# AdaLN block with two Mamba-2 layers on one core: modulated rows made in the first layer's loop instead of in a pass of their own

## The chip, the cores and the metric

One Trainium2 chip, one of its cores. The metric is the device time of one launch in microseconds (us). TensorE (PE) multiplies; VectorE (DVE), ScalarE (ACT) and GpSimd (POOL) do elementwise work; SyncE (SP) issues all the DMAs of this kernel. Each engine works through its own queue in order, and the queues are tied together by semaphores only: `x.wait_ge(s, n)` holds engine x, and everything queued behind it, until semaphore s has reached n.

## The reference

8 sequences of 1024 tokens, 512 wide, float32. `c` is 8x512 and `wmod` 512x3072.

```
mod = silu(c) @ wmod                      # 8 x 6 x 512: sa, ca, ga, sb, cb, gb
ga, gb = sign * max(|.|, 0.25)
h  = layernorm(x) * (1 + ca) + sa         # "modulated rows"; ca, sa are one row per sequence
r  = h
for two layers: r = r + mamba2(layernorm(r) * ln_w + ln_b)
x  = x + ga * r
h  = layernorm(x) * (1 + cb) + sb
x  = x + gb * channel_mix(h)              # RWKV channel mix
```

mamba2: one projection 512 -> 2320 (z, x, B, C, dt), a causal convolution of four taps, silu, a scan of the state space in chunks of 64 tokens, an addition of D*x, the gate silu(z), an RMS norm, and a projection 1024 -> 512. The modulated rows have two readers: the layer norm of layer 0, and layer 0's residual.

## The kernel before

Four stages follow each other, each a block of five engine programs with a barrier at its end: `prologue`, `mamba_layer` for layer 0, `mamba_layer` for layer 1, `channel_mix`.

`prologue` makes the six terms of `mod` and then streams all 8192 rows of `x` through SBUF, 1024 at a time in four buffers: SP loads them (L141), DVE takes mean and variance (L238, L243), POOL makes 1/std (L303 to L309), ACT normalises (L216), DVE multiplies by 1 + ca, which TensorE has spread over 128 partitions in PSUM (L250), POOL adds sa (L316), and SP stores them to `h0` in DRAM (L147). Beside this it stores the terms (`mod_dram`) and four of them turned into columns (`cols_dram`) for `channel_mix`.

`mamba_layer` works through the rows in blocks of 256 tokens (two tiles of 128), four blocks a sequence, 32 blocks a layer. The weights are loaded piece by piece into `stage` and split into a high and a low part (`split_high` on ACT, `split_low` on DVE); each float32 product is three matmuls of parts. Before the loop the first block is taken as far as its projections, and the second as far as its turned rows. The loop `body(b, s, n1, n2)` then handles three blocks at once: the scan, gate and output product of block (b, s), the projections and convolution of the next block `nxt`, and the layer norm and turn of the next but one, `nxt2`. The order within a body is written out by hand for every engine:

- SP: `load(nxt2)` fills `hn` (256 rows); then both 128-row halves of the residual into `res[:, 0]` and `res[:, 1]` (L488), each after its own earlier store; then, after each `finish`, its store (L492).
- DVE: `x_read` (L1017, L1023), `matrices` (L1038, L1041), `steps` (L962 to L970), `y_read` (L1053), `matrices`, `taps(nxt, 0)` (L1006), `y_read`, the same for the second pair of chunks, `low_g(b,s,0)` (L1058), `row_stats(nxt2)` (L936 to L941), `sum_parts` (L979 to L983), `taps(nxt, 1)`, `y_read`, `matrices(b,s,1,1)`, `stationary_sums` (L992), `normalise(nxt2)` (L946), `mean_square` (L1064), `y_read`, `finish(b,s,0)` (L1072), `taps` 2 and 3, `low_g(b,s,1)`, `taps` 4, `split_u`, `finish(b,s,1)`.
- POOL: `moving` and `skip_term` twice (L1169, L1180), `gate(b,s,0)` (L1189), `squares(b,s,0)` (L1198), `inv_std(nxt2)` (L1159, L1161), `moving(nxt, 0)` and `(nxt, 1)`, `inv_rms` (L1204), `gate(b,s,1)`, `squares`, `inv_rms`.
- ACT: among others `decays` (L812), `new_state` (L805), `conv_in` (L747 to L763), `high_g` (L819), `square_g` (L824).
- TensorE: `front` (L546 to L554), `exponents` (L570), `states` (L584), `outputs` (L596), the nine parts of the next block's projection between them (L508), after six of them the output product of the first half, after all nine the turn of nxt2 (L522) and the output product of the second half, which waits for `low_g(b,s,1)`.

Of the kernel before, what the change touches and what calls it, by code (L numbers as in the profile page):

```python
# [90 lines left out]
def prologue(nc, sems, x, h, cT, wmod, cst, mod_dram, cols_dram, nseq):  # L91

    NT = 8
    T = NT * P
    BUF = 4
    PART = 4
    with ExitStack() as ctx:
# [24 lines left out]
        s_mag, s_sgn, s_post, s_turned, s_cols = sem("mag"), sem("sgn"), sem("post"), sem("turned"), sem("cols")
        s_kept = sem("mod_kept")
        s_spread, s_shift = sem("spread"), sem("shift")
        s_load = [sem(f"load{k}") for k in range(BUF)]
        s_store = [sem(f"store{k}") for k in range(BUF)]
        s_bn, s_mv, s_var, s_rstd, s_off, s_offset = (
            sem("bn"), sem("mv"), sem("var"), sem("rstd"), sem("off"), sem("offset"))
        s_norm, s_mul, s_add = sem("norm"), sem("mul"), sem("add")
        block = ctx.enter_context(nc.Block())  # L130
        ident = small[:, 0:P]

        @block.sync
        def _(sp):
            def part(b, k):
                return bass.ds(b * T + k * PART * P, PART * P)

            def load(b):
                sp.wait_ge(s_store[b % BUF], 16 * (NT // PART) * (b // BUF))
                for k in range(NT // PART):  # L140
                    sp.dma_start(rows[:, b % BUF, k * PART:(k + 1) * PART, :],  # L141
                                 x[part(b, k), :].rearrange("(t p) d -> p t d", p=P)).then_inc(s_load[b % BUF], 16)

            def store(b):
                for k in range(NT // PART):
                    sp.wait_ge(s_add, NT * b + (k + 1) * PART)
                    sp.dma_start(h[part(b, k), :].rearrange("(t p) d -> p t d", p=P),  # L147
                                 rows[:, b % BUF, k * PART:(k + 1) * PART, :]).then_inc(s_store[b % BUF], 16)

            sp.dma_start(c_sb[:], cT).then_inc(s_c, 16)  # L150
            sp.dma_start(w_sb[:, :, 0:2 * DM], wmod[:, :, 0:2 * DM]).then_inc(s_w2, 16)
            load(0)
            sp.dma_start(small[:], cst[:, K_ID:NCST]).then_inc(s_id, 16)
            load(1)
            sp.dma_start(w_sb[:, :, 2 * DM:], wmod[:, :, 2 * DM:]).then_inc(s_w4, 16)
            load(2)
            load(3)
            for b in range(nseq):
                store(b)
                if b + BUF < nseq:  # L160
                    load(b + BUF)
                if b == 3:
                    sp.wait_ge(s_first, 2)
                    sp.wait_ge(s_post, 3)
                    sp.dma_start(mod_dram.rearrange("b (s d) -> b s d", s=6), mod_sb[:]).then_inc(s_kept, 16)
                    sp.wait_ge(s_cols, 1)
                    sp.dma_start(cols_dram.rearrange("b p k -> p b k"), cols_sb[:]).then_inc(s_kept, 16)
            sp.wait_ge(s_kept, 32)
            for k in range(BUF):
                sp.wait_ge(s_store[k], 16 * (NT // PART) * (nseq // BUF))  # L170

        @block.tensor
        def _(pe):
            def product(n):
                for k in range(KD):
# [1603 lines left out]
```

## Time and profile before

| | us |
|---|---|
| median of 3 runs | 4292.68 (4286.71 to 4296.34) |
| profiled execution | 4291.67 |
| its span, first to last instruction | 4289.9 |
| PE busy | 4005.1 (93%) |
| DVE busy | 3466.4 (81%) |
| ACT busy | 2900.8 (68%) |
| POOL busy | 2026.7 (47%) |

By the page's 40 slices of 107 us, PE is busy for 90% or more in all slices of the two layers but those where a layer begins (slices 1, 2 and 18), at the full granted clock; in the first two it is busy for 50 and 40%. `channel_mix` begins near 3626 us. A busy engine is not yet the one that sets the time: the rows below show who ends which wait.

### The profile page before, as it was taken

The numbers are of one execution on the slowest core, as the hardware profiler recorded it, in microseconds if no ns is written. First come the engines' busy times: TensorE is split into PE (matmuls) and PEld (weight loads), VectorE is DVE, ScalarE is ACT, GpSimd is POOL, SyncE is SP. The second block draws the span as 40 slices with busy tenths as digits, with TensorE's granted clock in tenths as the row PEclk, the third lists the DMA queues.
The fourth block names the chain that finished last, engine by engine and source line by source line (L and its number), as shares of the span: only waits on it lengthen the run. The fifth ranks groups of instructions, "written<-read, shape, count | busy, mean of one in ns | idle before, by whom it ended". The sixth has DMA issues, their size and how long they took to land. (4 is left out here: it accounts for less than half of the span.)

```text
span 4289.9 us, 100194 instructions
## 1 busy us (share of the span) xinstructions
PE 4005.1 (93%) x38872; PEld 3598.8 (84%) x38872; DVE 3466.4 (81%) x5227; ACT 2900.8 (68%) x4898; POOL 2026.7 (47%) x1572
## 2 busy tenths in 40 slices
PE   5499999999999999959999999999999996699999
PEld 1499989999999999958999999999999995577777
DVE  8588888888888888867888888888888885566664
ACT  4577767777777777746777777777777773666664
POOL 7344444444444444423444444444444443566664
PEclk6699999999999999989999999999999998899999
DMA  8400000000000000020000000000110002222220
GB/s 326 142 31 31 31 31 31 31 31 31 31 31 31 31 31 33 26 96 26 31 31 33 31 31 31 31 31 31 34 38 32 31 26 80 87 96 96 82 85 32
DMA packets 115764, 220.03 MB, mean 51 GB/s; under 512 B 10792, under 2 KB 20520, under 8 KB 114472
## 3 DMA queue, kind: packets, MB, share of 16 engines
q1 hardware_dynamic: 115376, 214.25, 14.1%
q8 instruction: 318, 5.21, 0.5%
q14 instruction: 70, 0.57, 0.0%
HBM read 146.97 MB, written 67.24 MB: 50 GB/s over the span
## 5 line engine op out<-in xcount | busy, mean ns | idle before, releaser
L508 PE MATMUL l_ring<-l_u_hi,l_wi_lo 128*128 128x256 f32 x4608 | 1317.4, 286 | 37.2 <-ACT l_zs L789 16.7
L508 PE MATMUL l_ring<-l_u_lo,l_wi_hi 128*128 128x256 f32 x4608 | 1295.6, 281 | 0.0
L508 PE MATMUL l_ring<-l_u_hi,l_wi_hi 128*128 128x256 f32 x4608 | 1295.3, 281 | 0.0
L1006 DVE SCALAR_TENSOR_TENSOR l_xc<-l_raw,l_prm,l_xc 128x256 f32<-128x256 f32 x1536 | 958.5, 668 | 96.3 <-ACT l_xc L763 78.1
L508 PEld LDWEIGHTS l_ring<-l_u_hi,l_wi_lo 128*128 128x128 f32 x4608 | 872.6, 189 | 63.3 <-issue 36.3
L508 PEld LDWEIGHTS l_ring<-l_u_lo,l_wi_hi 128*128 128x128 f32 x4608 | 873.2, 190 | 11.6
L1198 POOL TENSOR_TENSOR l_g<-l_g 128x512 f32<-128x512 f32 (+2 forms) x384 | 355.6, 926 | 1095.6 <-ACT l_g L824 1075.6
L508 PEld LDWEIGHTS l_ring<-l_u_hi,l_wi_hi 128*128 128x128 f32 x4608 | 873.0, 189 | 0.0
L1169 POOL TENSOR_TENSOR l_rhs<-l_cum,l_small 32x1024 fp32r<-32x1024 f32 x256 | 497.6, 1952 | 169.8 <-PE l_wide L570 121.2
L1189 POOL TENSOR_TENSOR l_g<-l_g,l_zs 128x1024 f32<-128x1024 f32 x128 | 306.0, 2390 | 450.4 <-DVE l_g L1053 448.9
L508 PE MATMUL l_ring<-l_wo_hi,l_g_lo 128*128 128x512 f32 x1024 | 414.6, 405 | 19.1 <-DVE l_g_lo L1058 11.3
L508 PE MATMUL l_ring<-l_wo_hi,l_g_hi 128*128 128x512 f32 x1024 | 405.6, 396 | 0.0
L508 PE MATMUL l_ring<-l_wo_lo,l_g_hi 128*128 128x512 f32 x1024 | 404.4, 395 | 0.0
L1023 DVE TENSOR_TENSOR l_xs<-l_wide,l_dt_t 64x1024 f32<-64x1024 f32 x256 | 312.9, 1222 | 77.5 <-PE l_wide L554 62.5
L805 ACT COPY l_xs<-l_wide 64x512 f32<-64x512 f32 x480 | 279.2, 582 | 140.3 <-PE l_wide L584 135.7
L812 ACT ACTIVATE l_e<-l_wide 128x1024 f32<-128x1024 f32 x256 | 261.5, 1022 | 138.7 <-PE l_wide L570 137.4
L1041 DVE TENSOR_TENSOR l_e<-l_e,l_ps_m 128x1024 f32<-128x1024 f32 x256 | 312.5, 1221 | 8.8
L1038 DVE TENSOR_TENSOR l_e<-l_e,l_ps_m 128x1024 f32<-128x1024 f32 x256 | 312.0, 1219 | 5.3 <-ACT l_e L812 0.7
L584 PE MATMUL l_wide<-l_xs,l_e 128*64 128x64 f32 x8192 | 296.9, 226 | 7.7 <-DVE l_e L1038 5.9
L584 PEld LDWEIGHTS l_wide<-l_xs,l_e 128*64 128x64 f32 x8192 | 261.7, 138 | 36.2 <-DVE l_e L1038 11.1
L763 ACT ACTIVATE l_xc<-l_raw,l_prm 128x256 f32<-128x256 f32 x512 | 280.3, 595 | 10.3 <-ACT l_raw L754 2.2
L596 PE MATMUL l_ps_y<-l_e,l_xs 128*64 128x64 f32 x8192 | 285.5, 223 | 0.3
(168 smaller groups left out, 8064.2 us busy)
## 6 DMA issues: line engine op xcount, KB each, us to landing
l_hn<-h_scratch SPq DMA_DIRECT2D x64, 512.0 KB, 3.8
l_res<-h_scratch SPq DMA_DIRECT2D x128, 256.0 KB, 3.7
h_scratch<-l_res SPq DMA_DIRECT2D x128, 256.0 KB, 2.1
m_rows<-in_x SPq DMA_DIRECT2D x16, 1024.0 KB, 9.4
h_scratch<-m_rows SPq DMA_DIRECT2D x16, 1024.0 KB, 7.3
f_x<-in_x SPq DMA_DIRECT2D x16, 1024.0 KB, 5.7
f_h<-h_scratch SPq DMA_DIRECT2D x16, 1024.0 KB, 7.9
out<-f_x SPq DMA_DIRECT2D x64, 256.0 KB, 2.0
```

The source lines that it names most:

```text
L508: last = nc.tensor.matmul(out, a, c, start=(k == 0), stop=(k == n - 1))
L584: last = nc.tensor.matmul(wide[r:r + NS, 1, k * NS:(k + 1) * NS], e2[:, h, :], xs[:, odd, h * NS:(h + 1) * NS], start=True, stop=True)
L596: last = nc.tensor.matmul(ps_y[r:r + NS, h // 2, :], xs[:, odd, h * NS:(h + 1) * NS], e[:, odd, h, :], start=True, stop=True)
L763: ins = nc.scalar.activation(acc_bc if c == 0 else xc[:, t0 - 1 + k, :], raw[:, (s + c) % 2, k, 0:TB], ACT.Identity, bias=prm_sb[:, bb:bb ...
L805: ins = nc.scalar.copy(out[:, a], wide[a * NS:(a + 1) * NS, 1, 512 * odd:512 * (odd + 1)] .rearrange("p (k n) -> p k n", n=NS))
L1006: ins = nc.vector.scalar_tensor_tensor(out=acc, in0=raw[:, (s + c) % 2, k, tap:tap + TB], scalar=prm_sb[:, w:w + 1], in1=acc, op0=ALU.mult ...
L1023: nc.vector.tensor_tensor(xs[rows, odd, :].rearrange("p (h n) -> p h n", n=NS), wide[rows, 0, :].rearrange("p (h n) -> p h n", n=NS), dt_t ...
L1038: nc.vector.tensor_tensor(e2[:], e[:, odd, :, CH - 1:CH].broadcast_to([P, NH, NS]), factor(CH), ALU.mult).then_inc(s_e2, 1)
L1041: nc.vector.tensor_tensor(e[:, odd], e[:, odd], factor(0), ALU.mult).then_inc(s_m, 1)
L1169: nc.gpsimd.tensor_tensor(rhs[0:32, c % 2], cum[0:32, s % 2, c * CH:(c + 1) * CH].unsqueeze(1) .broadcast_to([32, NH, CH]), const(K_DELTA, ...
L1189: nc.gpsimd.tensor_tensor(g[:, j], g[:, j], zs[:, s % 2, :, j * P:(j + 1) * P], ALU.mult).then_inc(s_gate, 1)
L1198: nc.gpsimd.tensor_tensor(g[:, j, 0:w], g[:, j, 0:w], g[:, j, w:2 * w], ALU.add).then_inc(s_sum, 1)
```

## The change

The streaming pass goes. `prologue` becomes `modulation`: six loads of `wmod`, six products, the terms (both gates first), the columns, and the two stores. Layer 0 reads `x` itself, and makes the modulated rows of a block where it lies in `hn`, two blocks ahead, before the layer norm that it had already:

- SP: `load` reads `x`; `load_row` broadcasts one 512-wide row of `mod_dram` over 128 partitions (256 KB). There is one buffer, `mod_row`, for the scale row and the shift row in turn: the scale row is loaded a block ahead, the shift row when the multiplications are done (s_mul). `keep` stores the modulated rows to `h0` for the residual.
- DVE: `raw_stats(nxt2)` after the first `matrices`; `row_stats(nxt2)` moves from behind `low_g(b,s,0)` to behind `taps(nxt, 1)` and now waits for the additions (s_add); `normalise` waits for `keep` as well.
- POOL: `raw_inv_std`, `raw_offset` ahead of `gate(b,s,0)`, `modulate` (two multiplications, two additions of 128x512) behind it; `inv_std(nxt2)` moves from ahead of `moving(nxt, 0)` to behind it.
- ACT: `raw_normalise(nxt2)` after `new_state(b,s,0,1)`.

In the opening of layer 0 blocks 0 and 1 go through the same steps; `raw_normalise(0,0)` stands ahead of the first weight split on ACT, `keep(0,0)` ahead of weight piece 5 on SP.

In both layers `res` becomes one half of 128 rows: the second half's load waits until the first half's store has landed. Layer 1 is otherwise as before, and `channel_mix` is not touched. The body runs with `n2` true in 30 of layer 0's 32 blocks.

```diff
+            for k, n in enumerate(order):
+                sp.dma_start(w_sb[:, n], wmod[:, :, n * DM:(n + 1) * DM]).then_inc(s_w[k], 16)
+                if k == 3:
+                    sp.dma_start(ident[:], cst[:, K_ID:K_ID + P]).then_inc(s_id, 16)
+            sp.wait_ge(s_term, 6)
+            sp.dma_start(mod_dram.rearrange("b (s d) -> b s d", s=6), mod_sb[:]).then_inc(s_kept, 16)
+            sp.wait_ge(s_cols, 1)
+            sp.dma_start(cols_dram.rearrange("b p k -> p b k"), cols_sb[:]).then_inc(s_kept, 16)
...
+        if first:
+            s_row, s_kept = sem("mod_row"), sem("row_kept")
+            s_xbn, s_xmv, s_xvar, s_xrstd = sem("x_bn"), sem("x_mv"), sem("x_var"), sem("x_rstd")
+            s_mul, s_add = sem("mod_mul"), sem("mod_add")
+            s_xoff, s_offset, s_xnorm = sem("x_off"), sem("x_offset"), sem("x_norm")
...
+            def load_row(b, term, out):
+                sp.dma_start(out, mod_dram[bass.ds(b, 1), term * DM:(term + 1) * DM].broadcast_to([P, DM])
+                             ).then_inc(s_row, 16)
+
+            def keep(b, s):
+                i = NB * b + s
+                kept = src[bass.ds(i * TB, TB), :]
+                sp.wait_ge(s_add, NPAIR * (i + 1))
+                sp.dma_start(kept.rearrange("(t p) d -> p t d", p=P), hn[:]
+                             ).then_inc(s_kept, 16)
+
             load(b0, 0)
+            if first:
+                load_row(0, 0, mod_row[:])
+                load_row(0, 1, first_shift)
             for n, (kind, k) in enumerate(pieces):
                 if n == 4:
                     sp.dma_start(e[:].rearrange("p a h t -> p (a h t)")[:, 0:K_ID], cst[:, 0:K_ID]).then_inc(s_shape, 16)
+                    if first:
+                        keep(0, 0)
                 if n == n_in:
                     load(b0, 1)
                 if n >= 4:
...
             def body(b, s, n1, n2):
                 i = NB * b + s
                 if n2:
                     load(*ahead(b, s, 2))
                 row = (i - NB * b0) * TB
-                for j in range(NPAIR):
-                    sp.wait_ge(s_store[j], 16 * i)
-                    sp.dma_start(res[:, j], src[bass.ds(row + j * P, P), :]
-                                 ).then_inc(s_res[j], 16)
-                for j in range(NPAIR):
-                    sp.wait_ge(s_out, NPAIR * i + j + 1)
-                    sp.dma_start(dst[bass.ds(row + j * P, P), :], res[:, j]).then_inc(s_store[j], 16)
+                sp.wait_ge(s_store[1], 16 * i)
+                sp.dma_start(res[:], src[bass.ds(row, P), :]).then_inc(s_res[0], 16)
+                if first and n2:
+                    nxt2, nxt3 = ahead(b, s, 2), ahead(b, s, 3)
+                    sp.wait_ge(s_mul, NPAIR * (i + 3))
+                    load_row(nxt2[0], 1, mod_row[:])
+                    keep(*nxt2)
+                    if not (isinstance(b, int) and b == nseq - 1 and s == NB - 3):
+                        load_row(nxt3[0], 0, mod_row[:])
+                sp.wait_ge(s_out, NPAIR * i + 1)
+                sp.dma_start(dst[bass.ds(row, P), :], res[:]).then_inc(s_store[0], 16)
+                sp.wait_ge(s_store[0], 16 * (i + 1))
+                sp.dma_start(res[:], src[bass.ds(row + P, P), :]).then_inc(s_res[1], 16)
+                sp.wait_ge(s_out, NPAIR * i + 2)
+                sp.dma_start(dst[bass.ds(row + P, P), :], res[:]).then_inc(s_store[1], 16)
 
             loop(sp, body)
             if not first:
...
+            def raw_normalise(b, s):
+                act.wait_ge(s_offset, NB * b + s + 1)
+                for t in range(NPAIR):
+                    nc.scalar.activation(hn[:, t, :], hn[:, t, :], ACT.Identity, bias=offset[:, t:t + 1],
+                                         scale=rstd[:, t:t + 1]).then_inc(s_xnorm, 1)
 
...
                 if n1:
                     z_read(*nxt, 1)
                 new_state(b, s, 0, 1)
+                if first and n2:
+                    raw_normalise(*ahead(b, s, 2))
                 decays(b, s, 1, 0)
                 if n1:
                     conv_in(*nxt, 1)
...
@@ -930,8 +833,12 @@
 
                 i = NB * b + s
                 m = NPAIR * i
-                dve.wait_ge(s_load, 16 * (i + 1))
-                dve.wait_ge(s_mv, m)
+                if first:
+                    dve.wait_ge(s_add, m + NPAIR)
+                    dve.wait_ge(s_xmv, m + NPAIR)
+                else:
+                    dve.wait_ge(s_load, 16 * (i + 1))
+                    dve.wait_ge(s_mv, m)
                 for t in range(NPAIR):
                     nc.vector.bn_stats(stats[:, t, :], hn[:, t, :]).then_inc(s_bn, 1)
                 dve.wait_ge(s_norm, m)
...
+            def raw_stats(b, s):
+
+                i = NB * b + s
+                m = NPAIR * i
+                dve.wait_ge(s_load, 16 * (i + 1))
+                dve.wait_ge(s_mv, m)
+                for t in range(NPAIR):
+                    nc.vector.bn_stats(stats[:, t, :], hn[:, t, :]).then_inc(s_xbn, 1)
+                dve.wait_ge(s_norm, m)
+                dve.wait_ge(s_xbn, m + NPAIR)
+                nc.vector.memset(spare, 0.0)
+                for t in range(NPAIR):
+                    nc.vector.bn_aggr(mv[:, t, :], stats[:, t, :]).then_inc(s_xmv, 1)
+
             def normalise(b, s):
+                if first:
+                    dve.wait_ge(s_kept, 16 * (NB * b + s + 1))
                 dve.wait_ge(s_rstd, NB * b + s + 1)
                 for t in range(NPAIR):
                     nc.vector.tensor_scalar(hn[:, t, :], hn[:, t, :], mv[:, t, 0:1], rstd[:, t:t + 1],
...
                 dve.wait_ge(s_res[j], 16 * (NB * b + s + 1))
-                nc.vector.scalar_tensor_tensor(out=res[:, j, :], in0=ring[:, bank(s, USE_O[j]), :], scalar=rr,
-                                               in1=res[:, j, :], op0=ALU.mult, op1=ALU.add
+                nc.vector.scalar_tensor_tensor(out=res[:], in0=ring[:, bank(s, USE_O[j]), :], scalar=rr,
+                                               in1=res[:], op0=ALU.mult, op1=ALU.add
                                                ).then_inc(s_out, 1)
...
             def body(b, s, n1, n2):
                 nxt, nxt2 = ahead(b, s, 1), ahead(b, s, 2)
                 x_read(b, s, 0)
                 matrices(b, s, 0, 0)
+                if first and n2:
+                    raw_stats(*nxt2)
                 if n1:
                     steps(*nxt)
                 y_read(b, s, 0, 0)
                 x_read(b, s, 1)
                 matrices(b, s, 1, 0)
                 low_g(b, s, 0)
-                if n2:
+                if n2 and not first:
                     row_stats(*nxt2)
                 if n1:
                     sum_parts(*nxt)
                     taps(*nxt, 1)
+                if n2 and first:
+                    row_stats(*nxt2)
                 y_read(b, s, 1, 0)
                 matrices(b, s, 1, 1)
...
+            def raw_inv_std(b, s):
+                m = NB * b + s
+                pool.wait_ge(s_xmv, NPAIR * (m + 1))
+                pool.wait_ge(s_norm, NPAIR * m)
+                nc.gpsimd.tensor_tensor(rstd, mv[:, :, 1], const(K_EPS, 2), ALU.add).then_inc(s_xvar, 1)
+                pool.wait_ge(s_xvar, m + 1)
+                nc.gpsimd.tensor_tensor(rstd, rstd, const(K_HALF, 2), ALU.pow).then_inc(s_xrstd, 1)
+
+            def raw_offset(b, s):
+                m = NB * b + s
+                pool.wait_ge(s_xrstd, m + 1)
+                nc.gpsimd.tensor_tensor(offset, mv[:, :, 0], rstd, ALU.mult).then_inc(s_xoff, 1)
+                pool.wait_ge(s_xoff, m + 1)
+                nc.gpsimd.tensor_tensor(offset, offset, const(K_MINUS, 1).broadcast_to([P, NPAIR]), ALU.mult
+                                        ).then_inc(s_offset, 1)
+
+            def modulate(b, s, scale_row, shift_row, rows):
+
+                m = NB * b + s
+                scale_loaded, shift_loaded = rows
+                pool.wait_ge(s_row, scale_loaded)
+                for t in range(NPAIR):
+                    pool.wait_ge(s_xnorm, NPAIR * m + t + 1)
+                    nc.gpsimd.tensor_tensor(hn[:, t, :], hn[:, t, :], scale_row, ALU.mult).then_inc(s_mul, 1)
+                pool.wait_ge(s_row, shift_loaded)
+                for t in range(NPAIR):
+                    pool.wait_ge(s_mul, NPAIR * m + t + 1)
+                    nc.gpsimd.tensor_tensor(hn[:, t, :], hn[:, t, :], shift_row, ALU.add).then_inc(s_add, 1)
...
                 moving(b, s, 3)
                 skip_term(b, s, 1)
+                if first and n2:
+                    raw_inv_std(*nxt2)
+                    raw_offset(*nxt2)
                 gate(b, s, 0)
+                if first and n2:
+                    i = NB * b + s
+                    modulate(*nxt2, mod_row[:], mod_row[:], (32 * (i + 1), 32 * (i + 1) + 16))
                 squares(b, s, 0)
-                if n2:
+                if n2 and not first:
                     inv_std(*nxt2)
                 if n1:
                     moving(*nxt, 0)
+                if n2 and first:
+                    inv_std(*nxt2)
+                if n1:
                     moving(*nxt, 1)
                 inv_rms(b, s, 0)
                 gate(b, s, 1)
```

## Rows read from the trace of the kernel before

**Rows 1.** Busy times of a stretch: from:to, its length, then busy us (instructions) per engine.
```profile
300.00:1000.00 700.00, 693.16 (x7437) 641.02 (x7436) 608.53 (x916) 504.42 (x858) 320.49 (x241) 1.00 0.09 32
```

**Rows 2.** Timeline of PE, one block: start, us, engine, line, operation, tiles, count.
```profile
516.71 0.71 PE L546 MATMUL l_ps_m<-l_cti,l_bti 64*128 64x128 f32 x4
...
562.09 1.03 PE L522 MATMUL l_wide<-l_small,l_hn 128*128 128x128 f32 x8
563.23 0.48 PE L508 MATMUL l_ring<-l_wo_hi,l_g_lo 128*128 128x512 f32 x1
...
569.12 0.37 PE L546 MATMUL l_ps_m<-l_cti,l_bti 64*128 64x128 f32 x1
```

**Rows 3.** Busy times of the tight stretch: PE, PEld, DVE, ACT, POOL.
```profile
540.64:563.09 22.45, 22.45 (x260) 20.88 (x259) 21.92 (x38) 14.12 (x27) 10.73 (x9) 1.00 0.04 13
```

**Rows 4.** Timeline of DVE in that block.
```profile
540.64 1.23 DVE L1058 TENSOR_TENSOR l_g_lo<-l_g,l_g_hi 128x1024 fp32r<-128x1024 f32 x1 [1.31 <-ACT l_g_hi L819]
...
548.53 0.68 DVE L1053 TENSOR_TENSOR l_g<-l_g,l_ps_y 128x512 f32<-128x512 f32 x1
...
550.38 1.22 DVE L1041 TENSOR_TENSOR l_e<-l_e,l_ps_m 128x1024 f32<-128x1024 f32 x1
...
554.26 0.75 DVE L1072 SCALAR_TENSOR_TENSOR l_res<-l_ring,l_columns,l_res 128x512 f32<-128x512 f32 x1
...
561.87 1.22 DVE L1058 TENSOR_TENSOR l_g_lo<-l_g,l_g_hi 128x1024 fp32r<-128x1024 f32 x1
```

**Rows 5.** Line L1006 between 300 and 1700: duration ns min/median/max.
```profile
L1006 DVE SCALAR_TENSOR_TENSOR l_xc<-l_raw,l_prm,l_xc x630: 470/484/2174, 301.7 to 1674.4; 128x256 f32<-128x256 f32 x158
```

**Rows 6.** Timeline: DVE and POOL at the same time, old pass and layer 0.
```profile
63.97 2.66 POOL L316 TENSOR_TENSOR m_rows<-m_rows,m_shift 128x512 f32<-128x512 f32 x2
65.44 1.47 DVE L265 TENSOR_SCALAR m_mag<-m_mod 8x512 f32<-8x512 f32 x1
...
525.03 1.78 DVE L962 SCALAR_TENSOR_TENSOR l_dt<-l_dtxy 128x256 f32<-128x256 f32 x1 [0.79 <-ACT l_dtxy L735]
...
544.20 1.33 POOL L1198 TENSOR_TENSOR l_g<-l_g 128x512 f32<-128x512 f32 x1 [8.50 <-ACT l_g L824]
544.30 1.52 DVE L1006 SCALAR_TENSOR_TENSOR l_xc<-l_raw,l_prm,l_xc 128x256 f32<-128x256 f32 x1
```

**Rows 7.** Timeline of POOL in that block.
```profile
533.32 2.39 POOL L1189 TENSOR_TENSOR l_g<-l_g,l_zs 128x1024 f32<-128x1024 f32 x1 [6.79 <-DVE l_g L1053]
...
548.24 3.99 POOL L1169 TENSOR_TENSOR l_rhs<-l_cum,l_small 32x1024 fp32r<-32x1024 f32 x2
```

**Rows 8.** Timeline of ACT, old pass and that block.
```profile
23.85 5.75 ACT L216 ACTIVATE m_rows<-m_rows,m_offset,m_rstd 128x512 f32<-128x512 f32 x8 [21.23 <-POOL m_offset L309]
...
534.72 1.03 ACT L812 ACTIVATE l_e<-l_wide 128x1024 f32<-128x1024 f32 x1 [1.94 <-PE l_wide L570]
```

**Rows 9.** Timeline of the old pass and of layer 0's opening.
```profile
9.28 9.66 PE L176 MATMUL m_ps<-m_w,m_sc 128*8 128x512 f32 x16 [9.28 <-DMA m_w<-in_wmod]
...
30.34 16.25 PE L176 MATMUL m_ps<-m_w,m_sc 128*8 128x512 f32 x32 [0.69 <-DMA m_w<-in_wmod]
...
133.34 0.36 SPq L457 DMA_DIRECT2D l_small<-in_cst  x1
...
173.52 1.28 DVE L936 BATCH_NORM_STATS2 l_stats<-l_hn 128x6 f32<-128x512 f32 x2
...
177.19 2.71 DVE L1006 SCALAR_TENSOR_TENSOR l_xc<-l_raw,l_prm,l_xc 128x256 f32<-128x256 f32 x6
```

**Rows 10.** The page's DMA issues: tiles, count, KB each, median us to landing.
```profile
l_hn<-h_scratch SPq DMA_DIRECT2D x64, 512.0 KB, 3.8
...
h_scratch<-l_res SPq DMA_DIRECT2D x128, 256.0 KB, 2.1
...
f_gates<-mod_scratch SPq DMA_DIRECT2D x16, 256.0 KB, 7.0
```

**Rows 11.** Row load of channel_mix at 3918.2, alone in its queue.
```profile
DMA to landing us min/median/max: 3.6/3.6/3.6
```

More of the change, by code:

```diff
@@ L122, in prologue @@
[L122 to L129, printed above, removed]
+        ps = ctx.enter_context(nc.psum_tensor("m_ps", [P, 6, DM], F32))
@@ L130, in prologue @@
+        ps_t = ctx.enter_context(nc.psum_tensor("m_ps_t", [P, DM], F32))
+        s_c, s_id, s_silu, s_kept = sem("c_loaded"), sem("id"), sem("silu"), sem("mod_kept")
+        s_w = [sem(f"w{k}") for k in range(6)]
+        s_mod, s_term, s_turned, s_cols = sem("mod"), sem("term"), sem("turned"), sem("cols")
+        s_raw, s_mag, s_sgn = sem("gate_raw"), sem("mag"), sem("sgn")
         block = ctx.enter_context(nc.Block())
-        ident = small[:, 0:P]
         @block.sync
         def _(sp):
[L135 to L148, printed above, removed]
-            sp.dma_start(c_sb[:], cT).then_inc(s_c, 16)
[L151 to L167, printed above, removed]
@@ L210, in _ @@
+            last.then_inc(s_turned, 1)
         @block.scalar
         def _(act):
-            def normalise(b):
-                act.wait_ge(s_offset, b + 1)
-                for t in range(NT):
-                    row = rows[:, b % BUF, t, :]
-                    nc.scalar.activation(row, row, ACT.Identity, bias=offset[:, b % 2, t:t + 1],
-                                         scale=rstd[:, b % 2, t:t + 1]).then_inc(s_norm, 1)
-            def keep_shift(b):
-                act.wait_ge(s_spread, b + 1)
-                act.wait_ge(s_add, max(NT * (b - 1), 0))
-                nc.scalar.copy(shift[:, b % 2, :], ps[:, b % 2, :]).then_inc(s_shift, 1)
@@ L882, in _ @@
             conv_in(b0, 0, 2, 2)
+            if first:
+                raw_normalise(0, 1)
             silu_x(b0, 0, 1)
@@ L1225, in _ @@
             pool.wait_ge(s_prm, 16 * (layer + 1))
+            if first:
+                raw_inv_std(0, 0)
+                raw_offset(0, 0)
+                modulate(0, 0, mod_row[:], first_shift, (32, 32))
             inv_std(b0, 0)
@@ L1229, in _ @@
             moving(b0, 0, 1)
+            if first:
+                raw_inv_std(0, 1)
+                raw_offset(0, 1)
+                modulate(0, 1, mod_row[:], first_shift, (32, 32))
             inv_std(b0, 1)
```

206 lines of the change are left out of this document (59 added, 147 removed).

## The prediction

> **What bounds the kernel now.** I began with the busy times by stage [rows 1]: in the steady layers TensorE is busy for 693.16 of 700 us at full clock, so whatever is added costs only where TensorE is made to wait for it. TensorE's timeline then gives one block, from one start of `front(b,s,0)` to the next: 569.12 - 516.71 = 52.41 us [rows 2].
>
> VectorE (DVE) comes next. From the start of `low_g(b,s,0)` at 540.64 to the end of `low_g(b,s,1)` at 561.87 + 1.22 = 563.09 it works for 21.92 of 22.45 us [rows 3, 4]. ScalarE sets the start (g_hi, after 1.31 us of idle), and the second output product of TensorE waits for the end: it begins at 563.23, the turn ahead of it ends at 562.09 + 1.03 = 563.12 [rows 2]. So this stretch, "the tight stretch" below, has about 0.1 us to spare, and DVE has room only outside it.
>
> The third thing is GpSimd (POOL). It is idle more than half of the time, but it isn't free to DVE. A conv tap (L1006) takes 484 ns as a median and up to 2174 [rows 5]. The tap that starts at 544.30, 0.1 us into a square sum of POOL of 1.33 us, takes 1.52 and ends 0.29 after it. L962, which has a tap's size, takes 1.78. In the old pass a tensor_scalar of 512 columns takes 1.47 beside POOL's 128x512 additions [rows 6]. So some operations of DVE are held to the end of POOL's instruction, about 0.28 us past it. Those that read PSUM aren't: L1041 over 1024 columns takes 1.22 us while POOL runs L1169 from 548.24 to 552.23 [rows 4, 7].
>
> **The streaming pass** ends at 133.34, when SP issues layer 0's first load [rows 9]. What is left is six products, each of eight matmuls, behind six loads of 1 MB. 2 MB had landed by 9.28, some 3 us a MB, so the pieces come at 6.2, 9.3 and on to 21. The first 16 matmuls took 9.66 us and 32 in a row 16.25, so another 16 add 6.6: 48 take 22.9 and end at 29.1, not held by the loads. Then the last term, eight transposes (1.03 for eight of 128 columns [rows 2]) and a copy, some 2 us, and two stores into HBM, the last in 1024 pieces of 32 bytes. No row has their landing; the ends are 2.1 and 7.0 us [rows 10], I take 4.5. The layer begins at 36 (34 to 39): 97 us are gone.
>
> **Layer 0's fill** gets longer, since its two first blocks go through a second chain. For block 1, `norm_all` now takes DVE from 173.52 to 177.19, 3.7 us: stats 1.5, two small POOL operations with their waits 1.1, the normalisation 1.0 [rows 9]. Ahead of this come raw stats 1.5, POOL's two and two more 1.7 (estimate from that 1.1), ScalarE 1.4 (2 x 0.72 [rows 8]), and four POOL operations of 1.25 (two additions took 2.66 [rows 6]), the first of which starts under ScalarE's second: 1.5 + 1.7 + 1.4 + 5.0 - 0.5 = 9.1 us. DVE stands in it, `taps(0,1,3)` and `silu_x(0,1,3)` are queued behind it, and the z products behind that. For block 0 the chain is as long; `keep(0,0)` and the wait for the first split in SP's queue put weight pieces 5 to 9 behind it too, but some is hidden by the landing of pieces 1 to 4: 8.5. Together 17.6 us; 10 if half is hidden by weights, 24 if the row loads ahead of the weights cost too.
>
> **Each block of layer 0**; 30 of its 32 have a next but one.
> - `raw_stats` on DVE: 1.5 us, after `matrices(b,s,0,0)`. DVE is idle for 0.79 us there, and L962 is held till 526.8 in any case [rows 6]. The rows' load lands 3.8 us after its issue at the block's start, 3 us after front [rows 10], in time at 524. I take 0; at most 1.5 - 0.8 = 0.7.
> - `raw_inv_std` and `raw_offset`: 1.7 us on POOL at 526.5, idle for 6.79 us ahead of `gate` at 533.32 [rows 7]. 0; they are small, so at most 0.3 by holding DVE.
> - `raw_normalise`: 1.4 us on ScalarE in the 1.94 us of idle time ahead of the exponential at 534.72 [rows 8]. 0; at most 0.4 if it starts late.
> - Two multiplications: POOL from 535.7 (the end of `gate` [rows 7]) to 538.2, while DVE reads PSUM. 0.
> - The shift row: SP has waited for s_mul and issues at 538.3. A row of this kind landed 3.6 us after issue with nothing in front of it [rows 11], and 7.0 as a median over all 16, most behind 1 MB loads [rows 10]. SP's queue is empty here; I take 3.6, so 542.0. Queued behind s_mul on SP are `keep`, the next scale row and the residual's store; the store is wanted at 555.0 [rows 4], so none is late. Queued behind the row's wait on POOL are the additions, `squares(0)` and `moving(0)`, which now stands ahead of `inv_std`.
> - The additions and what is behind them: POOL works without a break from 542.0, and DVE is in the tight stretch, with `sum_parts` and six taps, eight operations of the held kind after its cast (L981 by the tensor_scalar's row, L983 by the taps'). I walked both queues in turn: each POOL instruction holds one DVE operation to its own end + 0.28, and POOL's next waits for that. Additions end at 543.4 and 544.9, square sums at 546.5, 547.3 and 547.9, `moving(0)` (2.0 [rows 7]) at 550.2. The last taps follow, `row_stats` starts at 551.3, and `y_read(1,0)` at 552.9 instead of 548.53 [rows 4]: 4.4 us late. Behind it POOL and DVE meet as before, one `moving` over L992 and `gate` over the next tap, so nothing is made up before `low_g(1)`. `states` and `outputs` of the last quarter wait for it first, the output product last. Less the slack, 4.2 us of TensorE a block.
> - Ends of this term: 0 if POOL's work costs DVE nothing. If the row takes 7 us, `sum_parts` and most taps are through before the additions; DVE waits for s_add till 548 and then for rstd: 2.7. If rstd is late on top of the walk, 5.5.
>
> The Trainium skill (SBUF — State Buffer, section Who interferes with whom) has a rule that covers more than the rows: GpSimd's port pair is VectorE's second, locked for a whole instruction, and taken by copies, casts, tensor_scalar and whatever has two SBUF inputs. That includes L983, which no row shows beside a POOL operation; without L983 among the held ones the walk gives 3.5 us a block, 20 us less in all.
>
> **Half a residual buffer**, in both layers. The load for the second half can go only when the first half's store has landed: 555.0 + 2.1, then at most 3.8, the landing of twice the bytes [rows 4, 10]: 560.9. It is wanted by `finish(1)`, which waits for the output product that ends as the next block starts, at 569.1 [rows 2]. 0, and still 0 with 7.0 us for each landing (569.0).
>
> **Sum.** The profiled execution took 4291.67 us (span 4289.9; the median of the runs shown is 4292.68, 1 us more). 4291.7 - 97 + 17.6 + 30 x 4.2 = 4338 us.
>
> **Rivals.** With S for TensorE's loss per block the time is 4212 + 30 S, and the change is faster than before where S is under 2.6.
> - *POOL's work is hidden* (0.17), the other side: the additions and square sums find DVE in operations that aren't held, or it catches up. With S = 0.4: 4224. For it: POOL is idle for more than half of each block. Against: DVE has 0.5 us idle in the tight stretch, and the additions can't start before 538.3 + 3.6.
> - *The row is late* (0.17): S = 2.7, 4293, no change. For it: the median of 7.0. Against: those stood behind loads, this one doesn't.
> - *rstd is late as well* (0.08): S = 5.5, 4377. For it: `inv_std` has moved behind `moving(0)`. Against: `normalise` comes 3.6 us after the stats.
> - *The forecast* (0.58): S from 3.4 to 5, 4314 to 4362.
>
> Runs of this kernel can tell 0.2%, 9 us, from no change. Of the late-row case half lies within this, and a quarter on either side; so faster 0.22, same 0.10, slower 0.68. The range 4255 to 4370 leaves out most of the hidden case and what lies above 5.3 us a block.
>
> **What would show it.** Layer 0's first load at 34 to 39 us. Blocks of 56 to 57 us in layer 0 and still 52.4 in layer 1. TensorE idle ahead of L584 and of the second output product, released by DVE; L981, L983 and taps of 1.2 to 2 us that end 0.28 after a POOL instruction; a shift row that lands 3.6 us after issue. The forecast is wrong if layer 0's blocks stay under 55 us, or if DVE spends its time waiting for s_add instead of being held.

## The result and the profile after

The changed kernel takes 4320.09 us (median of four runs, 4313.69 to 4324.33) against 4291.36 (4286.71 to 4296.34, four runs): ratio 1.0064, 95% interval 1.0052 to 1.0076. It is slower by 29 us, where 46 were forecast; the profiled execution has a span of 4322.5 us, 32.6 more than before's.

Where the time went, by the same marks in both traces. The first two rows are loads in SP's queue that begin layer 0 and layer 1 (columns: start, duration, engine, line, operation); the third is the first instruction of TensorE's first block.

```profile
34.15 0.35 SPq L322 DMA_DIRECT2D l_small<-in_cst  x1
1909.80 0.34 SPq L322 DMA_DIRECT2D l_small<-in_cst  x1
...
114.31 1.01 PE L437 MATMUL l_ps_m<-l_cti,l_bti 64*128 64x128 f32 x3 [4.32 <-DVE l_wo_lo L827]
```

Layer 0 begins at 34.15 instead of 133.34 [rows 9]: 99.2 us gone. Its opening lasts 114.31 - 34.15 = 80.2 us; before it was 64.3 (first block at 197.59): 15.9 more. From there to layer 1 it is 1795.5 instead of 1682.7 us: 112.8 more, 3.76 in each of 30 blocks. Layer 1 took 3.4 us more, the channel mix 0.3 less. -99.2 + 15.9 + 112.8 + 3.4 - 0.3 = 32.6.

Layer 1's share is not the change's. Its blocks take 52.4 us as before (the medians of 31 are 52.38 and 52.37). But once TensorE stands for 3.87 us with nothing to wait for that the profile shows ("issue"), and the two blocks beside it take 56.4 and 54.7 us. The kernel before has such a stop too, in its layer 0, beside blocks of 55.7 and 53.9:

```profile
2612.25 1.21 PE L437 MATMUL l_ps_m<-l_cti,l_bti 64*128 64x128 f32 x4 [3.87 <-issue]
```

```profile
624.85 0.70 PE L546 MATMUL l_ps_m<-l_cti,l_bti 64*128 64x128 f32 x4 [3.28 <-issue]
```

Such stops come and go with the execution: of the two profiles of one kernel below (two rows), one has two in layer 0 and the other none. So a difference between two single profiles can hold some 5 us for each of them.

The busy times by stage (columns as in [rows 1]): 300 to 1000, which answers to [rows 1], and one block, from one start of `front` to the next; then the block of [rows 2] in the kernel before.

```profile
300.00:1000.00 700.00, 660.76 (x7009) 610.82 (x7005) 617.01 (x917) 487.83 (x823) 380.53 (x323) 0.98 0.15 48
515.79:571.88 56.09, 52.73 (x567) 48.47 (x567) 50.16 (x77) 39.30 (x68) 30.74 (x26) 1.00 0.14 48
```

```profile
516.71:569.12 52.41, 52.22 (x568) 48.35 (x567) 46.10 (x70) 38.15 (x66) 24.04 (x18) 1.00 0.09 32
```

TensorE has the same matmuls in a block and is idle for 56.09 - 52.73 = 3.4 us of it, where it had 52.41 - 52.22 = 0.2. Its timeline in that block, to be laid beside [rows 2], and what it waited for in layer 0's steady part (250 to 1750 us: total, times, longest):

```profile
553.42 1.15 PE L475 MATMUL l_wide<-l_xs,l_e 128*64 128x64 f32 x32 [2.42 <-DVE l_e L961]
571.88 0.37 PE L437 MATMUL l_ps_m<-l_cti,l_bti 64*128 64x128 f32 x1 [0.34 <-issue]
```

```profile
PE l_wide L475 <- DVE l_e L961: 67.9, 28, 2.6
PE l_ps_m L437 <- issue: 5.7, 6, 3.5
PE l_wide L461 <- DVE l_xs L946: 5.7, 11, 2.3
PE l_ring L399 <- DVE l_g_lo L981: 1.2, 5, 0.2
```

One wait makes nearly all of it: the last quarter's states (L475) for the decays that DVE scales behind `y_read(1,0)` (L961), 28 times 2.4 us. DVE and POOL in the same block, the tight stretch of [rows 4]:

```profile
539.99 1.23 DVE L981 TENSOR_TENSOR l_g_lo<-l_g,l_g_hi 128x1024 fp32r<-128x1024 f32 x1 [1.25 <-ACT l_g_hi L716]
541.13 1.37 DVE L902 CAST l_dtxy<-l_cum 128x256 fp32r<-128x256 f32 x1
542.53 1.28 DVE L904 TENSOR_SCALAR l_dtxy<-l_dtxy,l_small 128x256 f32<-128x256 f32 x1
543.85 1.40 DVE L906 TENSOR_TENSOR l_cum<-l_cum,l_dtxy 128x256 f32<-128x256 f32 x1
545.17 4.91 DVE L929 SCALAR_TENSOR_TENSOR l_xc<-l_raw,l_prm,l_xc 128x256 f32<-128x256 f32 x6
550.00 1.28 DVE L843 BATCH_NORM_STATS2 l_stats<-l_hn 128x6 f32<-128x512 f32 x2
...
551.58 0.65 DVE L976 TENSOR_TENSOR l_g<-l_g,l_ps_y 128x512 f32<-128x512 f32 x1
552.15 1.21 DVE L961 TENSOR_TENSOR l_e<-l_e,l_ps_m 128x1024 f32<-128x1024 f32 x1
```

```profile
535.08 2.54 POOL L1115 TENSOR_TENSOR l_hn<-l_hn,l_mod_row 128x512 f32<-128x512 f32 x2
540.72 2.94 POOL L1119 TENSOR_TENSOR l_hn<-l_hn,l_mod_row 128x512 f32<-128x512 f32 x2 [3.10 <-DMA l_mod_row<-mod_scratch]
543.62 2.83 POOL L1156 TENSOR_TENSOR l_g<-l_g 128x512 f32<-128x512 f32 x3
546.41 2.07 POOL L1127 TENSOR_TENSOR l_rhs<-l_cum,l_small 32x1024 fp32r<-32x1024 f32 x1
551.74 0.20 POOL L1088 TENSOR_TENSOR l_columns<-l_mv,l_small 128x2 f32<-128x2 f32 x1 [3.25 <-DVE l_mv L848]
```

Read the two together: POOL is busy without a break from 540.72 to 548.48. L902, L904 and L906 (0.29, 0.35 and 0.42 us where POOL rests, in the first experiment below) take 1.37, 1.28 and 1.40: one beside each addition, and L906 (from 543.85, with the additions over at 543.66) beside the first square sum, under which the additions have pushed it. The rest of the stretch is measured below from the start of `low_g(b,s,0)` (L981): row statistics at +10.01 us, `y_read(1,0)` (L976) at +11.59, where before had +7.89 [rows 4].

### The profile page after: what moved, and what is told of

Read it like the earlier page. It is cut to its first block and busy times, and to the rows that moved or that the text cites. A ratio compares the mean times of both kernels' runs of the same rounds, so it can differ in the third digit from the quotient of the medians.

```text
span 4322.5 us, 100642 instructions
## 1 busy us (share of the span) xinstructions
PE 4005.6 (93%) x38840; PEld 3616.7 (84%) x38840; DVE 3498.4 (81%) x5188; ACT 2900.1 (67%) x4890; POOL 2138.5 (49%) x1732
## 5 line engine op out<-in xcount | busy, mean ns | idle before, releaser
L929 DVE SCALAR_TENSOR_TENSOR l_xc<-l_raw,l_prm,l_xc 128x256 f32<-128x256 f32 x1536 | 979.8, 681 | 104.1 <-ACT l_xc L660 85.6
L946 DVE TENSOR_TENSOR l_xs<-l_wide,l_dt_t 64x1024 f32<-64x1024 f32 x256 | 312.9, 1222 | 78.1 <-PE l_wide L445 63.3
L475 PE MATMUL l_wide<-l_xs,l_e 128*64 128x64 f32 x8192 | 299.2, 227 | 82.8 <-DVE l_e L961 81.0
L475 PEld LDWEIGHTS l_wide<-l_xs,l_e 128*64 128x64 f32 x8192 | 263.8, 139 | 113.1 <-DVE l_e L961 88.2
L961 DVE TENSOR_TENSOR l_e<-l_e,l_ps_m 128x1024 f32<-128x1024 f32 x256 | 312.0, 1219 | 5.8 <-ACT l_e L709 1.2
L648 ACT COPY l_raw<-l_halo 128x6 f32<-128x6 f32 (+1 forms) x240 | 46.5, 194 | 379.5 <-PE l_ring L399 379.5
L487 PE MATMUL l_ps_y<-l_e,l_xs 128*64 128x64 f32 x8192 | 297.4, 228 | 2.9
```

The costliest lines, as they stand in the source:

```text
L475: last = nc.tensor.matmul(wide[r:r + NS, 1, k * NS:(k + 1) * NS], e2[:, h, :], xs[:, odd, h * NS:(h + 1) * NS], start=True, stop=True)
L487: last = nc.tensor.matmul(ps_y[r:r + NS, h // 2, :], xs[:, odd, h * NS:(h + 1) * NS], e[:, odd, h, :], start=True, stop=True)
L929: ins = nc.vector.scalar_tensor_tensor(out=acc, in0=raw[:, (s + c) % 2, k, tap:tap + TB], scalar=prm_sb[:, w:w + 1], in1=acc, op0=ALU.mult ...
L946: nc.vector.tensor_tensor(xs[rows, odd, :].rearrange("p (h n) -> p h n", n=NS), wide[rows, 0, :].rearrange("p (h n) -> p h n", n=NS), dt_t ...
L961: nc.vector.tensor_tensor(e2[:], e[:, odd, :, CH - 1:CH].broadcast_to([P, NH, NS]), factor(CH), ALU.mult).then_inc(s_e2, 1)
```

## The experiments

Every time has the ratio to the kernel before, with its 95% interval. The theory: POOL's additions, with squares and `moving(0)` right behind them, hold DVE's SBUF work in the tight stretch. The rivals: the late landing of the shift row; the two moved orders; the half residual buffer.

**The additions made small.**

```diff
-  nc.gpsimd.tensor_tensor(hn[:, t, :], hn[:, t, :], shift_row, ALU.add)
+  nc.gpsimd.tensor_tensor(hn[:, t, 0:8], hn[:, t, 0:8], shift_row[:, 0:8], ALU.add)
```

> The changed kernel with the two additions of the shift row cut from 512 to 8 columns each (the rest of the addition is left out); POOL still waits for the shift row, at about 540.7 us, and every semaphore stays. Theory (POOL's additions hold DVE's two-input SBUF work in the tight stretch): L904 and L906 fall from 1.28 and 1.40 us to their free 0.36 and 0.43, about 1.9 us less before the row statistics, squares start no earlier than ACT's square lets them. Gain 1.9 to 2.5 us in each of 30 blocks, so 57 to 75 us: 4245 to 4263. Rival 1 (what costs is that the shift row lands late and everything behind it on POOL is late): the wait stays, so the time stays, 4310 to 4325. Rival 2 (the moved order of the row statistics and inv_std alone costs): also 4310 to 4325.

Measured: 4215.05 us, ratio 0.9815 (0.9799 to 0.9832), 105 us below the changed kernel. DVE and POOL:

```profile
512.15 1.23 DVE L981 TENSOR_TENSOR l_g_lo<-l_g,l_g_hi 128x1024 fp32r<-128x1024 f32 x1 [1.21 <-ACT l_g_hi L716]
513.24 0.41 POOL L1119 TENSOR_TENSOR l_hn<-l_hn,l_mod_row 128x8 f32<-128x8 f32 x2 [3.42 <-DMA l_mod_row<-mod_scratch]
513.29 0.29 DVE L902 CAST l_dtxy<-l_cum 128x256 fp32r<-128x256 f32 x1
513.62 0.35 DVE L904 TENSOR_SCALAR l_dtxy<-l_dtxy,l_small 128x256 f32<-128x256 f32 x1
514.01 0.42 DVE L906 TENSOR_TENSOR l_cum<-l_cum,l_dtxy 128x256 f32<-128x256 f32 x1
514.35 4.11 DVE L929 SCALAR_TENSOR_TENSOR l_xc<-l_raw,l_prm,l_xc 128x256 f32<-128x256 f32 x6
515.80 2.99 POOL L1156 TENSOR_TENSOR l_g<-l_g 128x512 f32<-128x512 f32 x3 [2.15 <-ACT l_g L721]
518.38 1.28 DVE L843 BATCH_NORM_STATS2 l_stats<-l_hn 128x6 f32<-128x512 f32 x2
```

The row still lands as late (POOL waits 3.42 us) and both new orders stand, and yet the loss is gone: the wait of L475 fell from 67.9 to 1.0 us. So neither the row's lateness in itself nor the orders cost it. The gain was underrated (4245 to 4263 was expected): my expectation counted L904 and L906 only. The cast is held too (1.37 to 0.29), and six taps get 0.80 shorter, since 1.45 us of them go by before the squares. 1.08 + 0.93 + 0.98 + 0.80 = 3.8 us; the row statistics start at +6.23 instead of +10.01, 3.78 less.

**POOL's old order alone** (`inv_std` ahead of `moving(0)`):

```diff
-  if n2 and not first:
-      inv_std(*nxt2)
-  if n1:
-      moving(*nxt, 0)
-  if n2 and first:
-      inv_std(*nxt2)
-  if n1:
-      moving(*nxt, 1)
+  if n2:
+      inv_std(*nxt2)
+  if n1:
+      moving(*nxt, 0)
+      moving(*nxt, 1)
```

> The changed kernel with POOL's old order in the first layer: inv_std ahead of moving(0), so that moving(0) waits until the row statistics are done and no longer stands beside the taps. Theory: the six taps (4.91 us) lose what moving(0) (2.07 us, right behind the squares) holds of them, 0.8 to 1.5 us a block, and part of it is given back where both moving steps now stand beside the normalisation: 15 to 45 us less, 4275 to 4305. Rival 1 (the row): unchanged, 4315 to 4325. Rival 2 (POOL should not wait: inv_std late, gate(1) later): slower, 4330 to 4380, with the wait of L961 for y_read or of DVE for POOL's rstd longer.

Measured: 4321.28 us, 1.0076 (1.0059 to 1.0093): no gain, where 15 to 45 us were expected. TensorE's timeline, its waits (250 to 1750 us), and POOL's `moving` beside DVE's L915:

```profile
545.42 1.15 PE L475 MATMUL l_wide<-l_xs,l_e 128*64 128x64 f32 x32 [0.90 <-DVE l_e L961]
```

```profile
PE l_wide L475 <- DVE l_e L961: 26.2, 28, 1.1
PE l_ring L399 <- DVE l_res L995: 20.9, 27, 1.6
PE l_ring L399 <- DVE l_g_lo L981: 20.1, 19, 1.2
```

```profile
544.70 3.75 POOL L1127 TENSOR_TENSOR l_rhs<-l_cum,l_small 32x1024 fp32r<-32x1024 f32 x2
...
546.65 2.02 DVE L915 TENSOR_SCALAR l_lhs<-l_cum 32x128 fp32r<-32x128 f32 x2
```

The step expected did happen: the six taps take 3.39 us instead of 4.91, `y_read(1,0)` comes at +10.07, 1.5 us earlier, and the wait of L475 falls from 2.42 to 0.90. But both `moving` steps now stand beside L915, which takes 2.02 us instead of 0.35. So `finish(0)` (L995) comes no earlier (18.07 us behind `low_g(b,s,0)` against 17.92), nor does `low_g(b,s,1)` (24.35 against 24.23). TensorE now waits for both: for the PSUM bank that `finish(0)` frees, 20.9 us in all, and with the second output product for `low_g(b,s,1)`, 20.1 us in all where it was 1.2. DVE's stretch had not become shorter; only the place of the wait moved.

**A place of its own for the scale row**, so that both rows are loaded at the block's start and the additions follow the multiplications:

```diff
+  scale_row = g_lo[:].rearrange("p k t -> p (k t)")[:, 0:DM].bitcast(F32)
...
 # SP, in the block
-  sp.wait_ge(s_mul, NPAIR * (i + 3))
+  load_row(nxt2[0], 0, scale_row)
   load_row(nxt2[0], 1, mod_row[:])
   keep(*nxt2)
-  load_row(nxt3[0], 0, mod_row[:])   # but for the last
 # DVE, low_g(b, s, 0)
+  dve.wait_ge(s_mul, NPAIR * (NB * b + s + 3))
... # POOL waits for both rows at once, and the opening uses the same two places
```

> The changed kernel with a place of its own for the scale row (the first half of g_lo, which is free from the second output product of a block to low_g(0) of the next), so that both rows are loaded at the block's start and the additions follow the multiplications at once, at about 537.6 to 540.2 us, beside DVE's PSUM reads and its idle time. All the arithmetic is there and the new orders stay. Theory: L904 and L906 are free again and the taps are held only by squares and moving(0); the row statistics start about 3 us earlier, 52.5 to 53.5 us a block; 75 to 105 us less: 4215 to 4245, granted clock back to 1.00. Rival 2 (the moved order is the cost): little changes, 4300 to 4320. A rival that the additions hold DVE wherever they stand: 4290 to 4320, with DVE's x_read and matrices longer.

Measured: 4213.64 us, 0.9817 (0.9800 to 0.9833), 1 us under the range expected; measured again, 4219.57, 0.9833 (0.9819 to 0.9846):

> e4_two_rows once more, as the partner of e6_opening on the same chip. Ratio to the kernel before 0.980 to 0.984, as measured.

```profile
510.12 2.54 POOL L1117 TENSOR_TENSOR l_hn<-l_hn,l_mod_row 128x512 f32<-128x512 f32 x2
512.63 1.23 DVE L981 TENSOR_TENSOR l_g_lo<-l_g,l_g_hi 128x1024 fp32r<-128x1024 f32 x1 [1.34 <-ACT l_g_hi L714]
...
519.12 1.27 DVE L841 BATCH_NORM_STATS2 l_stats<-l_hn 128x6 f32<-128x512 f32 x2
...
520.70 0.66 DVE L974 TENSOR_TENSOR l_g<-l_g,l_ps_y 128x512 f32<-128x512 f32 x1
```

```profile
300.00:1000.00 700.00, 690.55 (x7468) 639.16 (x7467) 611.33 (x983) 518.27 (x876) 398.88 (x345) 1.00 0.15 51
```

All the arithmetic is there, only 3 us earlier in the block, while DVE reads PSUM and waits for g_hi: `y_read(1,0)` at +8.07, TensorE's wait for L959 (the same line as L961) 1.4 us in all, its busy time 690.55 of 700. This is the version that beats both kernels, by 1.7 to 1.8% the one before and by 2.3 to 2.5% the changed one.

**The same with both old orders** (row statistics straight behind `low_g(0)`):

```diff
+  if n2:
+      row_stats(*nxt2)        # DVE, ahead of sum_parts and taps(1)
 # and POOL's order as above
```

> As e4_two_rows, and with both old orders: row statistics straight behind low_g(0) on DVE, inv_std ahead of moving(0) on POOL. Theory: the block is that of the kernel before (52.2 to 52.8 us a block) with the raw statistics hidden; total 4200 to 4225, that is 1.5 to 2% faster than the kernel before and 2.2 to 2.8% faster than the changed one. If squares and moving(0) beside the taps cost nothing it equals e4_two_rows within 5 us; if the theory's share for moving(0) is right it is 10 to 30 us below e4_two_rows.

Measured: 4222.77 us, 0.9839 (0.9822 to 0.9855): within the theory's range, but no better than the two rows alone, 3 to 9 us above their two medians, a difference that their intervals don't tell from nothing. TensorE waits seven times for L959, 7.0 us in all. The 10 to 30 us that the old orders were to give, if `moving(0)` had its share, did not appear: the new orders cost nothing once the additions are out of the way.

**The changed kernel with both old orders**, the additions left in place:

> The changed kernel with both old orders and the additions left where they are: row statistics straight behind low_g(0), inv_std ahead of moving(0). Theory: the row statistics then wait for the additions until 3.6 us behind low_g(0)'s start, and L902, L904, L906 and the taps come under the squares and both moving steps instead; y_read(1,0) comes about 13.5 to 14.5 us behind low_g(0)'s start, where the changed kernel has 11.6: 2 to 3 us a block more, 4375 to 4410. Rival (the new orders themselves are what costs): faster than the changed kernel, 4230 to 4300.

Measured: 4371.66 us, 1.0183 (1.0165 to 1.0201); 52 us above the changed kernel, 3 us short of the 4375 to 4410 expected.

```profile
554.39 1.23 DVE L981 TENSOR_TENSOR l_g_lo<-l_g,l_g_hi 128x1024 fp32r<-128x1024 f32 x1 [1.21 <-ACT l_g_hi L716]
...
558.04 1.29 DVE L843 BATCH_NORM_STATS2 l_stats<-l_hn 128x6 f32<-128x512 f32 x2 [2.42 <-POOL l_hn L1117]
...
567.00 0.68 DVE L976 TENSOR_TENSOR l_g<-l_g,l_ps_y 128x512 f32<-128x512 f32 x1
```

DVE stands idle for 2.42 us for the additions, and the taps still meet squares and moving: `y_read(1,0)` at +12.61, where 13.5 to 14.5 was expected. So the two new orders together are what keeps the change from costing 80 us rather than 29 (POOL's alone is worth nothing, as its own run showed).

**The additions on DVE**, ahead of the row statistics:

```diff
 # DVE, ahead of row_stats(*nxt2); POOL's additions go
+  nc.vector.tensor_tensor(hn[:, t, :], hn[:, t, :], shift_row, ALU.add).then_inc(s_add, 1)
```

> The changed kernel with the two additions of the shift row taken from POOL to DVE, right ahead of the row statistics (opening too); orders and rows as they are. Theory: POOL's additions cost 3.8 us of DVE's time a block because they hold L902, L904, L906 and push the taps under the squares and moving(0); on DVE itself two additions of 128x512 cost about 1.3 us (half of L981's 1.23 us each, beside moving(0) 1 to 2 us more). Row statistics start 1.5 to 2.5 us earlier than in the changed kernel: 45 to 75 us less, 4245 to 4275, between e1_small_adds (4215) and the changed kernel (4320). Rival (the work itself, wherever it stands, is what DVE's stretch can't take): 4300 to 4330.

Measured: 4306.26 us, 1.0038 (1.0027 to 1.0048): 14 us below the changed kernel where 45 to 75 were expected, and near the rival's 4300 to 4330.

```profile
534.71 1.23 DVE L988 TENSOR_TENSOR l_g_lo<-l_g,l_g_hi 128x1024 fp32r<-128x1024 f32 x1 [1.25 <-ACT l_g_hi L716]
...
540.93 3.25 DVE L837 TENSOR_TENSOR l_hn<-l_hn,l_mod_row 128x512 f32<-128x512 f32 x2
541.29 2.34 POOL L1132 TENSOR_TENSOR l_rhs<-l_cum,l_small 32x1024 fp32r<-32x1024 f32 x1
544.21 1.29 DVE L850 BATCH_NORM_STATS2 l_stats<-l_hn 128x6 f32<-128x512 f32 x2
```

The cast and its neighbours are free again, but now the additions are what `moving(0)` holds: two take 3.25 us, and the row statistics start at +9.50 against +10.01. 0.5 us in each of 30 blocks makes the 14 us. TensorE's wait for L968 (the same line as L961) falls only from 67.9 to 53.7 us. The work fits in neither engine's share of this stretch; it must leave the stretch.

**Half a residual buffer in the kernel before**, nothing else changed:

> The kernel before, with one change: the residual goes through one half buffer (both layers), with the pass over the rows and everything else as it was. Theory: the second half's load starts when the first half is stored and lands long before its finish, so no change: ratio 0.998 to 1.002. Rival (part of the slowdown of the changed kernel, 0.1 us in each of 64 blocks or more, is this buffer's): ratio 1.002 to 1.005, with a wait of DVE for l_res.

Measured: 4287.79 us, 0.9997 (0.9987 to 1.0007). No cost.

**Block 1's raw chain taken ahead in the opening**, on top of the two rows:

```diff
-  if n == n_in:
+  if n == (6 if first else n_in):
       load(b0, 1)
+  if first and n == n_in + 1:
+      keep(0, 1)
 # raw_stats(0, 1), raw_normalise(0, 1), modulate(0, 1) likewise ahead on DVE, ACT, POOL
```

> e4_two_rows with block 1's raw chain taken ahead in the opening: its load right behind the first turned block (about 56 us rather than 62), its raw statistics behind the constants on DVE (about 63 rather than 80.9), its multiplication and addition ahead of moving on POOL, its normalisation ahead of silu_bc on ACT, the store of its rows between the weight pieces. Theory (the changed opening costs 15.9 us more than before's because ACT waits 9.3 us for the offset and DVE 7.6 us for the additions, at 75 to 90 us, and the first block's chain holds another 5 to 8): the second half of it goes, 7 to 11 us less than e4_again, ratio to it 0.9974 to 0.9984. Rival (the weight pieces set the end of the opening, and the waits are cover): within 2 us of e4_again.

Measured: 4217.52 us, 0.9828 (0.9815 to 0.9842), no difference from its partner's 0.9833. From the first load of layer 0 to the first block the profiled executions have 116.69 - 34.15 = 82.5 us (partner) and 113.79 - 35.79 = 78.0: 4.5 us where 7 to 11 were forecast. The partner's other profile has 115.42 - 34.75 = 80.7, which leaves 2.7, and the medians show nothing. Six taps of the opening, and POOL beside them:

```profile
75.06 2.73 POOL L1116 TENSOR_TENSOR l_hn<-l_hn,l_g_lo 128x512 f32<-128x512 f32 x2 [3.32 <-ACT l_hn L593]
77.75 2.89 POOL L1119 TENSOR_TENSOR l_hn<-l_hn,l_mod_row 128x512 f32<-128x512 f32 x2
...
76.57 8.83 DVE L926 SCALAR_TENSOR_TENSOR l_xc<-l_raw,l_prm,l_xc 128x256 f32<-128x256 f32 x6
```

The same six take 5.88 us in the partner. The chain that was moved out of ACT's and DVE's waits holds the taps instead, as in the loop, which my expectation had left out.

## Why the prediction was right

The forecast was 4338 us (range 4255 to 4370), slower; it came to 4320. Point by point, by its own steps:

- **The pass removed.** Walked: layer 0 begins at 36, 97 us gone. Measured: 34.15 and 99.2.
- **Layer 0's fill.** Walked: 17.6 us more. Measured: 15.9. Moving its second half ahead shortens it by 2.7 to 4.5 us in the traces, and by nothing in the medians.
- **raw_stats, raw_inv_std, raw_normalise, the multiplications: 0 each.** The two-rows kernel keeps all of them in the block, and its blocks are as long as those of the kernel before: the medians of 29 blocks of layer 0 are 52.43 and 52.39 us in its two profiles, and 52.39 of 30 before. From the first block to layer 1 the two profiles have 1694.3 and 1684.2 us against 1682.7. The first has two of the "issue" stops of some 3.5 us, each beside blocks of 55 to 56 us, the kernel before has one, and the second has none. With what the stops add taken out (some 13, 5 and 0 us), 4 to 6 us are left in 30 blocks. So 0 each is right for the ordinary block, and the mean is off by 0.1 to 0.2 us.
- **The shift row.** Walked: issued at 538.3, landed at 542.0. Measured: issued at 537.65, POOL goes on at 540.72, 3.1 us. This block's front is 0.9 us earlier than that of the block walked (515.79 against 516.71); with 0.9 added, walk and trace differ by 0.4.
- **The additions and what is behind them.** Walked: `row_stats` at 551.3 and `y_read(1,0)` at 552.9. Measured, with the same 0.9 added: 550.9 and 552.5. The cause is shown from two sides: with the additions made small, or moved ahead, the loss goes (105 us by 30 blocks, 3.5; and 101 to 106, 3.4 to 3.5); moved to DVE under `moving(0)`, nearly all of it stays.
- **Which ops are held.** The prediction took L981 and L983 of the kernel before (L904 and L906 here) and the taps as held. L906, a difference of two SBUF tiles, is: 1.40 us against 0.42. That was the rule that the prediction drew from the Trainium skill (SBUF — State Buffer, section Who interferes with whom), and by that rule the trace agrees. The same page names casts, and my walk had the cast go by ahead of the additions: they came in time to hold it, and L902 takes 1.37 us, 0.29 without them.
- **S, the price of a block**, was walked as 4.2 us and is 3.8 (112.8 / 30): 13 of the 14 us by which the forecast lay above the profiled execution (4324.33; the median is 4 lower). The 3.8 holds a part that the walk had no term for: where the clock stays at 1.00 the block loses 3.3 us, and the rest is lost where it falls (last section). So the nearness of 3.8 to 4.2 is partly luck. Counted from the front, `y_read(1,0)` comes at 551.58 - 515.79 = 35.8 us where it was 548.53 - 516.71 = 31.8 [rows 2, 4]: 4.0 us late where 4.4 were walked, because the row landed sooner. "Nothing is made up before low_g(1)" was wrong by 0.7: `low_g(1)` is 3.3 us late (48.4 against 45.2 from the front). That the second output product would wait as well was wrong: those waits are 1.2 us from 250 to 1750. On the other side the block of 515.79 is 3.7 us longer though TensorE waits only 2.4 of it for L961; 0.3 are a wait for L946 in its first half, 0.3 the last row's "issue", and 0.5 are busy time (52.73 against 52.22 us for the same matmuls at the full clock), whose cause stays open.
- **The half residual buffer**: 0 walked, ratio 0.9997 measured.
- **The rivals.** "POOL's work is hidden" and "the row is late" are refuted by the held operations and by the row's 3.1 us. "rstd is late" did not occur: POOL waits for DVE's l_mv (3.25 us), not DVE for POOL, and `inv_std` brought ahead gains nothing.

What brings on the "issue" stops, and whether both old orders cost the two-rows kernel anything, stays open; neither was pursued.

## What to carry to other kernels

Before adding work to an engine that is half idle, look at which operations of its neighbour run at that minute; here two POOL additions of 1.3 us cost DVE 3.8, and the same two, 3 us earlier, cost it nothing. Ask what makes a piece of work stand where it stands: here it was a missing buffer of 2 KB a partition, and a tile that is dead at that hour gave the place. And when a wait goes without the time falling (the old order on POOL), look for the wait that took its place on the same engine, before calling the mechanism wrong.

## What the runs showed of the hardware

**Behind a stall of 2.5 us TensorE's clock falls in about half of the blocks, and those blocks take 0.8 us more.** The rows are of the changed kernel: two groups of matmuls right behind a wait, then the stretch from 497 to 500 and the block that holds it, where the seventh figure is the granted clock.

```profile
496.77 1.15 PE L475 MATMUL l_wide<-l_xs,l_e 128*64 128x64 f32 x32 [2.48 <-DVE l_e L961]
498.03 1.98 PE L487 MATMUL l_ps_y<-l_e,l_xs 128*64 128x64 f32 x32
...
497.00:500.00 3.00, 2.90 (x65) 2.64 (x61) 2.40 (x6) 1.16 (x2) 1.41 (x2) 0.65 0.00 0
459.33:515.79 56.46, 53.68 (x567) 49.72 (x566) 49.69 (x75) 39.52 (x67) 30.62 (x26) 0.97 0.16 48
```

After 2.48 us of idle time the clock granted from 497 to 500 is 0.65, a mixture of the lower level (1.2 GHz) and the full one (2.4 GHz), and from 500 to 509 it is 0.93; L487's 32 matmuls take 1.98 us there, and 1.15 behind the waits where the clock stays up. In the next block, that of 515.79 with a wait of 2.42 us, it stays at 1.00. Of the 28 blocks between 230 and 1811 us it stays at 1.00 in 13 (median 55.68 us, TensorE busy for 52.3 to 52.8) and falls to 0.97 in 13 (median 56.46, busy for 53.5 to 54.0); two more, at 0.94, have a second wait or stop ahead. So the blocks with a fall are 0.8 us longer, and they are about half of all. Of the 3.8 us that a block loses against the 52.4 of before, 3.3 come without a fall and some 0.4 with it. In the two-rows kernel, where the wait is gone, the mean over 300 to 1000 is 1.00 again (0.98 in the changed kernel).

**What is held, and what isn't, beside POOL's SBUF work**: cast 128x256 1.37 us (0.29 free), tensor_scalar 1.28 (0.35), a two-input operation of 256 columns 1.40 (0.42), two additions of 512 columns 3.25 us beside `moving(0)`. Not held are batch statistics over 512 columns, 1.29 us for two beside the squares (558.04 in the old-order run) and 1.28 with POOL idle (550.00), and an operation of 1024 columns with one input in PSUM (L961), 1.22 beside the multiplications (536.27) and 1.22 with POOL idle (527.88).
